# A fused attention and soft-mixture kernel: row 0's omega on another engine, and the last row in another order

## The chip, the cores and the metric

The kernel runs on one core of one Trainium2 chip. A core has five engines with an instruction stream each: TensorE (PE, with its weight loads shown as PEld), VectorE (DVE), ScalarE (ACT), GpSimd (POOL) and SyncE (SP), which here only issues transfers. They meet at semaphores. The metric is the device time of one execution in microseconds (us); lower is better.

## The reference, cut to what matters

The input x is 16 rows (batch entries) of 256 tokens by 128 channels. Each row is layer-normalised, and two results are added to it: a causal linear attention with exponential features, and a soft mixture of experts with 8 x 64 = 512 slots.

```python
def features(x, omega, nodes, weights):              # 16 heads of 8, 2 x 32 features each
    xn = x / max(norm(x), 1e-12)
    arg = clip(einsum('bhtd,rhdm->rbhtm', xn, omega) * sqrt(2 s) - s, -20, 20)
    return exp(arg) / sqrt(M) * sqrt(weights)
# attention, per head: causal sums of k-features x v, and of k-features
out = ctx / max(den, 1e-6)                           # then @ Wout + bout
# experts
logits   = einsum('bsd,etd->bset', rms(xn), rms(slot_embeds))
dispatch = softmax(logits, axis=1)                   # over the tokens
slots    = einsum('bsd,bset->betd', rms(xn), dispatch)
processed = gelu(slots @ w1) @ w2
combine  = softmax(logits, over the 512 slots)
out      = einsum('bnd,bsn->bsd', processed, combine)
```

## The kernel before

The kernel works through 16 rows. Rows 0 and 1, and rows 14 and 15, are written out; rows 2 to 13 run in a hardware loop of six turns with two rows each. Every engine's stream is ordered by hand: a function `row(b, first, nxt, nxt2)` exists once for each engine, `first_row()` replaces it for row 0, and `nxt` and `nxt2` are false where no next (second next) row exists. Work of neighbouring rows is interleaved: in row b's stretch the attention of row b-1 is finished, and the layer norm and the q, k, v of rows b+1 and b+2 are made.

The order of TensorE in a row is: `logits_tokens`, the last two `scores` of the row before (there are eight, 0 to 7, one for each pair of heads), `logits_turned` (the logits transposed), `lump_low` (contexts of the row before, first half), `shift` (subtracts the maxima), `project` 0 and 1 (features' arguments), `slot_sums`, `qkv_product` of the next row, `slots_transposed`, `scores` 0 and 1, `lump_high` (contexts, second half), `scores` 2 and 3, `hidden` (two halves), `project` 2 and 3, `processed_low`, `ctx_transposed`, `processed_high`, `attn_back`, `combine`, `attention_out`, `transposes` of row b+2, `scores` 4 and 5.

The other engines feed it. ScalarE runs `feature_exp` (four in a row, each for two scores), `evac_b` (copies of scores out of PSUM), `ctx_copy`, `dispatch_exp`, `combine_exp`, `slots_high`, the two `gelu` (between two table loads), `proc_copy` (two), `stack_high` and `xt_high`. VectorE runs `token_maximum` (two), `slot_maxima` (L871), `clip` (L830), `slots_norm`, `evac_a`, `ctx_norm`, the layer norm (`ln_stats` L768 to L776), and so on. GpSimd multiplies masks and splits low parts.

The projection needs `omega` scaled by `om_scale` as two half-precision parts: `omega_st` (high) and `omega_lo` (low). On GpSimd, L485 scales `omega_f` in place, L488 casts it to `omega_st`, L490 subtracts for `omega_lo`. Then SP waits for `om_s` = 3, copies partitions of both into `omega_st` with four transfers (L394, L395, counted by `d_dup`), and after these turns the stacked q and k of row 0 by a transposing transfer (`turn_stack`, L362). `project` waits for `d_dup` and for the turned stack (`d_st`). Behind L490 GpSimd has `residual` (L454), `place_v` (L464, four copies) and the low part of w1 (L495).

`zeros(n)` are products of the identity with zeros that nobody reads. PSUM has four pairs of banks: `p_s`, `p_t`, `x01`, `x23`. `home(b, g)` says where the contexts of row b stand: for g = 1 in bank 1 of `x01`, except for the last row.

The last row (row 15) on TensorE ends with `scores` 6 and 7, `attention_out` of row 14, `lump_low`, `lump_high`, `combine` chunks 0 and 1, `ctx_transposed`, `combine` chunks 2 and 3, `attn_back`, `attention_out`.

Of the kernel before, what the change touches and what calls it, by code (L numbers as in the profile page):

```python
# [9 lines left out]
ALU = mybir.AluOpType  # L10
ACT = mybir.ActivationFunctionType
# [82 lines left out]
def build(nc, x, Wqkv, bqkv, Wout, bout, omega, nodes, weights, gamma_x, gamma_slot, slot_embeds,  # L94
          w1, w2, out):
    with ExitStack() as ctx:
# [202 lines left out]
        def home(b, g):  # L299

            if is_row(b, B - 1):
                return (x01, p_s)[g][:, :, 384:512]
            if g == 1:
                return x01[:, 1, 0:256].rearrange("p (j t) -> p j t", j=TILES)
            return p_s[:, :, 384:512]

        def heads_out(b):

            return p_t if is_row(b, B - 1) else x23

        def load_omega(eng):
# [30 lines left out]
        def _(sp):  # L342
# [46 lines left out]
            sp.dma_start(wout_sb[:, :], Wout).then_inc(d_late, 16)  # L389

            sp.wait_ge(om_s, 3)
            for u in range(2):
                o = 64 * u
                sp.dma_start(omega_st[o + 16:o + 32, :, :], omega_st[o:o + 16, :, :]).then_inc(d_dup, 16)  # L394
                sp.dma_start(omega_st[o + 32:o + 48, :, :], omega_lo[o:o + 16, :, :]).then_inc(d_dup, 16)  # L395
            sp.wait_ge(st_zero, 1)
            turn_stack((0, 0))

# [20 lines left out]
        def _(pool):  # L419
# [60 lines left out]

            pool.wait_ge(d_om, 16 * 8)
            pool.wait_ge(f_root, 1)
            for r in range(R):
                v = omega_f[:, :, :].rearrange("p g (h r m) -> p (g h) r m", h=2, r=R)[:, :, r, :]
                last = pool.tensor_scalar(v, v, om_scale[:, r:r + 1], None, ALU.mult)  # L485
            last.then_inc(om_s, 1)
            pool.wait_ge(om_s, 1)
            pool.tensor_copy(omega_st[:, :, :], omega_f[:, :, :]).then_inc(om_s, 1)  # L488
            pool.wait_ge(om_s, 2)
            pool.tensor_tensor(omega_lo[:, :, :], omega_f[:, :, :], omega_st[:, :, :], ALU.subtract).then_inc(om_s, 1)  # L490
            pool.wait_ge(d_bo, 16)
            residual((0, 0))
            place_v((0, 0))
            pool.wait_ge(w1_s, 2)
# [50 lines left out]
        def _(act):  # L545
# [112 lines left out]
            act.wait_ge(f_pos, 1)  # L658
            nc.scalar.activation(coef_ln[:, :], coef_pos[:, :], ACT.Ln).then_inc(f_ln, 1)
            stack_high(b0)  # L660
            nc.scalar.activation(stacked(2), parted(), ACT.Copy).then_inc(stcp_ok, 1)
            act.wait_ge(d_w1, 16)
            nc.scalar.activation(w1_hi[:, :], w1_f[:, :], ACT.Copy, scale=gx_col[:, 0:1]).then_inc(w1_s, 1)
# [4 lines left out]
            def first_row():  # L668
# [20 lines left out]
                proc_copy(b, 1)  # L689
                feature_exp(b, 2)  # L690
                stack_high(b1)
                xt_high(b2)
                feature_exp(b, 3)
# [3 lines left out]
            def row(b, first, nxt, nxt2):  # L697
# [11 lines left out]
                if nxt2:  # L709
                    ln_root(b2)  # L710
                slots_high(b)
                evac_b(b, 0)
                feature_exp(b, 1)
                evac_b(b, 1)
                ctx_copy(bp, 1)
                evac_b(b, 2)
# [10 lines left out]
                nc.scalar.preload_act_table_set(LN_EXP)  # L727
                proc_copy(b, 0)
                proc_copy(b, 1)
                if nxt:  # L730
                    attn_copy(bp)
                feature_exp(b, 2)
                feature_exp(b, 3)
                if nxt2:
                    xt_high(b2)
# [312 lines left out]
        def _(pe):  # L1048
# [84 lines left out]
            def lump_high(b, last):  # L1133

                after(pe, ea_ok, count(b, 6, 6))
                if last:
                    pe.wait_ge(tl_ok, 3)
                    pe.wait_ge(mb_ok, 8 * B - 1)
                else:
                    after(pe, mb_ok, count(b, 8, 8))  # L1140
                    after(pe, slv_ok, count(b, 2, 4))
                context(b, 2)
                context(b, 3)
# [84 lines left out]
            def hidden(b, first, nxt, half):  # L1228
                if half == 0:
                    after(pe, sll_ok, count(b, 1, 1))  # L1230
                    after(pe, slh_ok, count(b, 1, 1))
                elif nxt:
                    after(pe, qkvs_ok, count(b, 1, 2))
                else:
                    after(pe, ec_ok, count(b, 1, 1))
                for m in (2 * half, 2 * half + 1):
                    if m == 1 and not first:
# [58 lines left out]
            def first_row():  # L1296
# [3 lines left out]
                pe.wait_ge(se_l, 1)  # L1300
                logits_tokens(b, True)
                zeros(2)
                logits_turned(b)
                zeros(1)
                shift(b)
# [27 lines left out]
            def row(b, first, nxt, nxt2):  # L1333
# [14 lines left out]
                if nxt:  # L1348
                    qkv_product(b1)
                slots_transposed(b)  # L1350
                scores(b, 0)
                scores(b, 1)
                lump_high(bp, False)
                scores(b, 2)
# [25 lines left out]
            lump_high(last_row, True)  # L1380
            combine(last_row, (0, 1))
            ctx_transposed(last_row)
            combine(last_row, (2, 3))
            attn_back(last_row)
# [27 lines left out]
```

## Time and profile before

| what | value |
|---|---|
| runs | 448.77, 448.81, 450.43 us; median 448.81 us |
| profiled execution, whole time | 450.54 us |
| its span, first to last instruction | 448.8 us (1.74 us lie around it) |
| TensorE busy | 433.7 us, 97% |
| VectorE, ScalarE, GpSimd busy | 348.0 (78%), 318.4 (71%), 189.0 us (42%) |
| granted TensorE clock, mean | 0.991 |

The table is read from the first part of the page and from the runs. TensorE is busy nearly all the time. Row 0 takes about the first 45 us and the last row the last 38 us. The timeline's columns are start (us), duration (us), engine, line, operation, output<-input, shapes and count; in square brackets stands the engine's idle time just before and what ended it.

### The profile page before, as it was taken

The page shows a single profiled execution, that of the slowest core. Times are in us where ns is not written, and L with a number is a line of the kernel's source. Part 1 is how long each engine was busy: PE and PEld are TensorE (multiplying, and loading weights), DVE is VectorE, ACT ScalarE, POOL GpSimd, SP SyncE. Part 2 cuts the span into 40 slices and gives each one's busy share as a digit, 9 for nine tenths or more (in the row PEclk, how much of TensorE's full clock was granted, in tenths as well). Part 3 has the DMA queues.
Part 4 walks back from the last instruction along what each step waited for, and adds up shares of the span by engine and source line. Part 5 has one row for each costly group of instructions (what it writes and reads, how often), then busy time and mean ns, then how long its engine had stood idle before and what let it go on. Part 6 is the DMA issues. An engine that isn't in the chain of part 4 may idle for free.

```text
span 448.8 us, 15775 instructions
## 1 busy us (share of the span) xinstructions
PE 433.7 (97%) x5722; PEld 363.2 (81%) x5722; DVE 348.0 (78%) x872; ACT 318.4 (71%) x529; POOL 189.0 (42%) x281
## 2 busy tenths in 40 slices
PE   6789999999999999999999999999999999999986
PEld 3478788898888889888888988888898888889775
DVE  7967796978778697877969787796978779576643
ACT  4448696876858687685868768586876858676671
POOL 5605554344346434534643443464344346434310
PEclk9889999999999999999999999999999999999999
DMA  4410302030200203020020302012030201103001
GB/s 94 97 31 0 63 9 55 14 60 15 48 24 12 46 12 60 12 47 23 15 44 12 58 12 47 23 19 39 12 58 12 47 12 25 35 1 61 2 1 25
DMA packets 45323, 14.37 MB, mean 32 GB/s; under 512 B 35376, under 2 KB 45168, under 8 KB 45296
## 3 DMA queue, kind: packets, MB, share of 16 engines
q1 hardware_dynamic: 44448, 13.48, 14.6%
q10 hardware_dynamic: 720, 0.53, 0.4%
q8 instruction: 17, 0.28, 0.3%
q0 software_dynamic: 128, 0.01, 0.1%
q14 instruction: 10, 0.08, 0.1%
HBM read 3.44 MB, written 2.10 MB: 12 GB/s over the span
## 4 chain that ended last, share of the span: by engine, by line
PE 92%; DVE 4%; ACT 3%; issue 1%; ACTq 0%; DVEq 0%
PE x L1052 19%; PE p_s L1102 10%; PE p_t L1102 8%; PE x L1217 8%; PE x L1249 7%; PE x L1258 6%; PE x L1270 6%; PE p_s L1115 5%; PE x L1115 5%; PE x L1190 3%; PE p_s L1087 2%; PE x L1201 2%; PE x L1225 2%; PE x L1166 2%; PE p_t L1087 1%; PE x L1209 1%
## 5 line engine op out<-in xcount | busy, mean ns | idle before, releaser
L479 POOL TENSOR_TENSOR s_sb<-s_sb,causal 128x256 f32<-128x256 f32 x96 | 68.3, 733 | 80.9 <-ACT s_sb L582 80.9
L576 ACT ACTIVATE feat<-arg,f_bias 128x1024 f32<-128x1024 f32 x64 | 71.8, 1147 | 8.3 <-DVE arg L830 8.3
L830 DVE TENSOR_SCALAR arg<-p_s,f_low,f_high 128x1024 f32<-128x1024 f32 x32 | 42.9, 1340 | 20.4 <-PE p_s L1087 13.9
L1102 PEld LDWEIGHTS p_s<-feat 64*64 64x64 f32 x1024 | 38.8, 132 | 17.5 <-issue 16.0
L323 POOL TENSOR_TENSOR qk_sq<-qkv 128x512 f32<-128x512 f32 x15 | 15.6, 1040 | 86.7 <-DVE qkv L807 86.7
L1102 PE MATMUL p_s<-feat 64*64 64x256 f32 (+3 forms) x1024 | 49.5, 309 | 1.6 <-ACT feat L576 1.6
L473 POOL TENSOR_TENSOR s_sb<-s_sb,causal 128x512 f32<-128x512 f32 x30 | 37.6, 1276 | 25.1 <-ACT s_sb L588 25.1
L1102 PE MATMUL p_t<-feat 64*64 64x256 f32 (+3 forms) x1024 | 47.2, 299 | 0.3 <-issue 0.3
L1102 PEld LDWEIGHTS p_t<-feat 64*64 64x64 f32 x1024 | 41.2, 133 | 1.9 <-issue 0.4
L830 DVE TENSOR_SCALAR arg<-p_t,f_low,f_high 128x1024 f32<-128x1024 f32 x32 | 42.7, 1336 | 0.0
L1217 PEld LDWEIGHTS x<-xg,disp 128*128 128x128 f32 x256 | 31.3, 199 | 8.2 <-ACT disp L604 8.2
L1217 PE MATMUL x<-xg,disp 128*128 128x129 f32 x256 | 34.5, 289 | 0.7 <-ACT disp L604 0.5
L1249 PEld LDWEIGHTS x<-w_sb,hid_t 128*128 128x128 f32 x256 | 29.8, 191 | 6.6 <-ACT hid_t L616 6.2
L582 ACT ACTIVATE s_sb<-p_s 128x384 f32<-128x384 f32 x48 | 23.5, 490 | 15.0 <-PE p_s L1102 15.0
L1249 PE MATMUL x<-w_sb,hid_t 128*128 128x128 f32 x256 | 32.8, 281 | 0.1
L871 DVE TENSOR_REDUCE maxima<-x 128x2 bf16<-128x512 f32 x32 | 20.6, 685 | 15.9 <-PE x L1190 15.9
L616 ACT ACTIVATE hid_t<-x 128x1024 f32<-128x1024 f32 x32 | 32.7, 1021 | 0.3
L588 ACT ACTIVATE s_sb<-p_s 128x768 f32<-128x768 f32 x15 | 12.2, 813 | 27.6 <-PE p_s L1102 27.6
L1270 PE MATMUL x<-proc,comb_t 128*128 128x129 f32 x256 | 31.5, 275 | 0.0
L1258 PE MATMUL x<-w_sb,hid_t 128*128 128x128 f32 x256 | 31.3, 275 | 0.0
L1258 PEld LDWEIGHTS x<-w_sb,hid_t 128*128 128x128 f32 x256 | 29.8, 192 | 0.4 <-issue 0.4
L1270 PEld LDWEIGHTS x<-proc,comb_t 128*128 128x128 f32 x256 | 29.9, 191 | 0.2 <-issue 0.2
(165 smaller groups left out, 1038.8 us busy)
## 6 DMA issues: line engine op xcount, KB each, us to landing
xin<-in_L_attn_x_dram SPq DMA_DIRECT2D x31, 64.0 KB, 2.3
out_dram<-out_sb SPq DMA_DIRECT2D x31, 64.0 KB, 2.1
se_rows<-n_L_ffn_slot_embeds_dram SPq DMA_DIRECT2D x2, 128.0 KB, 4.6
w_f<-in_L_ffn_w_dram SPq DMA_DIRECT2D x1, 256.0 KB, 4.0
w_sb<-in_L_ffn_w_dram SPq DMA_DIRECT2D x1, 256.0 KB, 3.9
stack_t<-stack SPq DMA_TRANSPOSE x16, 4.3
wqkv_f<-in_L_attn_Wqkv_dram ACTq DMA_DIRECT2D x1, 192.0 KB, 3.9
bqkv_bc<-in_L_attn_bqkv_dram ACTq DMA_DIRECT2D x1, 192.0 KB, 4.9
```

Source lines behind the costliest of these rows:

```text
L473: pool.tensor_tensor(v, v, m, ALU.mult).then_inc(mb_ok, 1)
L479: pool.tensor_tensor(v, v, m, ALU.mult).then_inc(mb_ok, 1)
L576: nc.scalar.activation(feat[:, k:k + 2, :], arg[:, k:k + 2, :], ACT.Exp, bias=f_bias[:, 0:1]).then_inc(fe_ok, 1)
L616: nc.scalar.activation(hid_t[:, 2 * half:2 * half + 2, :], (x01, x23)[half][:, :, :], ACT.Gelu).then_inc(ge_ok, 1)
L830: nc.vector.tensor_scalar(arg[:, k:k + 2, :], (p_s, p_t)[g % 2][:, :, :], f_low[:, 0:1], f_high[:, 0:1], ALU.max, ALU.min).then_inc(cl_ok, 1)
L1052: mm = nc.tensor.matmul(dst, a, w, start=start and i == 0, stop=stop and i == 2, skip_group_check=True)
L1102: mm = nc.tensor.matmul(dst[rows:rows + 64, u, o:o + hi - lo], f[:, T + keys:T + keys + 64], f[:, lo:hi], start=True, stop=True, skip_grou ...
L1115: mm = nc.tensor.matmul(dst[32 * q:32 * q + 32, j, :], vw[:, b[1], kt, QUADS * a + q, :], s_sb[:, p, q % 2, o:o + 128], start=(kt == 0 and ...
L1217: mm = nc.tensor.matmul(x01[:, half, 129 * (c % 2):129 * (c % 2) + 129], disp[:, j, 128 * c:128 * c + 128], xg[:, b[1], j, :], start=(j == ...
L1249: nc.tensor.matmul(x01[:, c // 2, o:o + 128], hid_t[:, m, 128 * c:128 * c + 128], w2_sb[:, m, :], start=(m == 0 and c % 2 == 0), stop=Fals ...
L1258: mm = nc.tensor.matmul(x01[:, c // 2, o:o + 128], hid_t[:, m, 128 * c:128 * c + 128], w2_sb[:, m, :], start=False, stop=(m == 3), skip_gr ...
L1270: mm = nc.tensor.matmul(x23[:, 0, 129 * j:129 * j + 129], comb_t[:, c, 128 * j:128 * j + 128], proc[:, c, :], start=(c == 0 and j == 0), s ...
```

## The change

Six things change.

1. Row 0's omega moves. ScalarE writes the scaled high part `omega_st` straight from `omega_f` (two instructions, one for each r) ahead of `stack_high`, and scales `omega_f` in place (two more) behind the two stack copies. GpSimd keeps the subtraction for `omega_lo`, now behind `residual`, and it waits also for two transfers (`d_dup` 32), since these write `omega_st`. SP copies the high part as soon as it is there, then turns the stack, then copies the low part.
2. Row 0 has three `zeros` in place of two ahead of `logits_turned`, and two in place of one behind it.
3. At row 0's end ScalarE copies the transposed x of row 2 (`xt_high`) ahead of row 1's `stack_high`.
4. In the last row, row 14's second half of the contexts (`lump_high`) is multiplied ahead of `slots_transposed` and not behind `scores` 1. It goes to bank 1 of `x23` and waits for the `combine_exp` that reads that bank. `ctx_copy` of it goes ahead of `slots_high`. `hidden` half 1 waits for that copy.
5. In the last row ScalarE runs `feature_exp` 2 and 3 ahead of the two `proc_copy`.
6. At the very end `ctx_transposed` stands behind one chunk of `combine`, and three chunks follow it.

```diff
@@ home
+            if g == 1 and is_row(b, B - 2):
+                return x23[:, 1, 0:256].rearrange("p (j t) -> p j t", j=TILES)
@@ sync
+            sp.wait_ge(om_s, 1)
+            for u in range(2):
+                o = 64 * u
+                sp.dma_start(omega_st[o + 16:o + 32, :, :], omega_st[o:o + 16, :, :]).then_inc(d_dup, 16)
+            sp.wait_ge(st_zero, 1)
+            turn_stack((0, 0))
             sp.wait_ge(om_s, 3)
             for u in range(2):
                 o = 64 * u
-                sp.dma_start(omega_st[o + 16:o + 32, :, :], omega_st[o:o + 16, :, :]).then_inc(d_dup, 16)
                 sp.dma_start(omega_st[o + 32:o + 48, :, :], omega_lo[o:o + 16, :, :]).then_inc(d_dup, 16)
-            sp.wait_ge(st_zero, 1)
-            turn_stack((0, 0))
@@ gpsimd
-            pool.wait_ge(d_om, 16 * 8)
-            pool.wait_ge(f_root, 1)
-            for r in range(R):
-                v = omega_f[:, :, :].rearrange("p g (h r m) -> p (g h) r m", h=2, r=R)[:, :, r, :]
-                last = pool.tensor_scalar(v, v, om_scale[:, r:r + 1], None, ALU.mult)
-            last.then_inc(om_s, 1)
-            pool.wait_ge(om_s, 1)
-            pool.tensor_copy(omega_st[:, :, :], omega_f[:, :, :]).then_inc(om_s, 1)
-            pool.wait_ge(om_s, 2)
-            pool.tensor_tensor(omega_lo[:, :, :], omega_f[:, :, :], omega_st[:, :, :], ALU.subtract).then_inc(om_s, 1)
             pool.wait_ge(d_bo, 16)
             residual((0, 0))
+            pool.wait_ge(om_s, 2)
+            pool.wait_ge(d_dup, 32)
+            pool.tensor_tensor(omega_lo[:, :, :], omega_f[:, :, :], omega_st[:, :, :], ALU.subtract).then_inc(om_s, 1)
@@ scalar, ahead of row 0
+            act.wait_ge(d_om, 16 * 8)
+            for r in range(R):
+                last = nc.scalar.activation(omega_part(omega_st, r), omega_part(omega_f, r), ACT.Copy,
+                                            scale=om_scale[:, r:r + 1])
+            last.then_inc(om_s, 1)
             stack_high(b0)
             nc.scalar.activation(stacked(2), parted(), ACT.Copy).then_inc(stcp_ok, 1)
+            act.wait_ge(om_s, 1)
+            for r in range(R):
+                last = nc.scalar.activation(omega_part(omega_f, r), omega_part(omega_f, r), ACT.Copy,
+                                            scale=om_scale[:, r:r + 1])
+            last.then_inc(om_s, 1)
@@ scalar, first_row
                 feature_exp(b, 2)
+                xt_high(b2)
                 stack_high(b1)
-                xt_high(b2)
@@ tensor, lump_high
-                    after(pe, slv_ok, count(b, 2, 4))
+                    if is_row(b, B - 2):
+                        pe.wait_ge(ec_ok, B)
+                    else:
+                        after(pe, slv_ok, count(b, 2, 4))
@@ tensor, hidden, second half of the last row
                     after(pe, ec_ok, count(b, 1, 1))
+                    after(pe, cs_ok, count(b, 2, 0))
@@ tensor, first_row
+                zeros(3)
+                logits_turned(b)
                 zeros(2)
-                logits_turned(b)
-                zeros(1)
                 shift(b)
```

The rest of the diff is order, and the built streams show it. Row 0 on ScalarE, from the table load ahead of the q and k roots to the split of w1, before:

```order
L656 ACT_TABLE_LOAD
L548 ACTIVATE small<-small 128x64
L550 ACTIVATE small<-small 128x64
L659 ACTIVATE coef_ln<-coef_pos 128x1
L569 ACTIVATE stack<-qk_n 128x32x16
L661 ACTIVATE stack<-qk_n 128x32x16
L663 ACTIVATE w_hi<-w_f,gx_col 128x512
L665 ACTIVATE w_f<-w_f,gx_col 128x512
```

and now:

```order
L658 ACT_TABLE_LOAD
L550 ACTIVATE small<-small 128x64
L552 ACTIVATE small<-small 128x64
L661 ACTIVATE coef_ln<-coef_pos 128x1
L664 ACTIVATE omega_st<-omega_f,om_scale 128x8x32 x2
L571 ACTIVATE stack<-qk_n 128x32x16
L668 ACTIVATE stack<-qk_n 128x32x16
L671 ACTIVATE omega_f<-omega_f,om_scale 128x8x32 x2
L675 ACTIVATE w_hi<-w_f,gx_col 128x512
L677 ACTIVATE w_f<-w_f,gx_col 128x512
```

Two omega instructions stand ahead of the stack copies and two behind them. GpSimd at the same place, from its last constants to row 1's residual, before:

```order
L446 MEMSET vw 128x4x4 x4
L485 TENSOR_SCALAR omega_f<-omega_f,om_scale 128x8x32 x2
L488 CAST omega_st<-omega_f 128x512
L490 TENSOR_TENSOR omega_lo<-omega_f,omega_st 128x512
L454 TENSOR_TENSOR xres<-xin,bout_bc 128x256
L464 COPY vw<-qkv 128x2x4x8 x4
L495 TENSOR_TENSOR w_lo<-w_f,w_hi 128x512
```

and now:

```order
L455 MEMSET vw 128x4x4 x4
L463 TENSOR_TENSOR xres<-xin,bout_bc 128x256
L494 TENSOR_TENSOR omega_lo<-omega_f,omega_st 128x512
L473 COPY vw<-qkv 128x2x4x8 x4
L497 TENSOR_TENSOR w_lo<-w_f,w_hi 128x512
L463 TENSOR_TENSOR xres<-xin,bout_bc 128x256
```

Three instructions are gone from GpSimd, and the residual passed the subtraction. The last row on ScalarE, from the first features to the last copies of scores, before:

```order
L576 ACTIVATE feat<-arg,f_bias 128x1024
L612 ACTIVATE slot_hi<-x 128x512
L582 ACTIVATE s_sb<-p_s 128x384
L576 ACTIVATE feat<-arg,f_bias 128x1024
L582 ACTIVATE s_sb<-p_t 128x384
L593 ACTIVATE ctx_sb<-x 128x256
L582 ACTIVATE s_sb<-p_s 128x384
L582 ACTIVATE s_sb<-p_t 128x384
L720 ACT_TABLE_LOAD
L616 ACTIVATE hid_t<-x 128x1024 x2
L727 ACT_TABLE_LOAD
L621 ACTIVATE proc<-x 128x2x128 x2
```

(behind them come the two `feat` of L576), and now:

```order
L578 ACTIVATE feat<-arg,f_bias 128x1024
L595 ACTIVATE ctx_sb<-x 128x256
L614 ACTIVATE slot_hi<-x 128x512
L584 ACTIVATE s_sb<-p_s 128x384
L578 ACTIVATE feat<-arg,f_bias 128x1024
L584 ACTIVATE s_sb<-p_t 128x384
L584 ACTIVATE s_sb<-p_s 128x384
L584 ACTIVATE s_sb<-p_t 128x384
L735 ACT_TABLE_LOAD
L618 ACTIVATE hid_t<-x 128x1024 x2
L742 ACT_TABLE_LOAD
L578 ACTIVATE feat<-arg,f_bias 128x1024 x2
```

The context copy is ahead of the slots' copy, and the two features are ahead of the `proc` copies, which now follow. TensorE at the very end, from row 14's output product on, before:

```order
L1166 MATMUL x<-wout_sb,attn_t 128x128 x2
L1115 MATMUL x<-s_sb,vw 32x128 x24
L1115 MATMUL p_s<-s_sb,vw 32x128 x24
L1270 MATMUL x<-proc,comb_t 128x129 x4
L1154 MATMUL p_t<-ident,ctx_sb 128x128 x4
L1270 MATMUL x<-proc,comb_t 128x129 x4
L1160 MATMUL p_t<-ident,attn 128x128 x2
```

and now:

```order
L1187 MATMUL x<-wout_sb,attn_t 128x128 x2
L1133 MATMUL x<-s_sb,vw 32x128 x24
L1133 MATMUL p_s<-s_sb,vw 32x128 x24
L1292 MATMUL x<-proc,comb_t 128x129 x2
L1175 MATMUL p_t<-ident,ctx_sb 128x128 x4
L1292 MATMUL x<-proc,comb_t 128x129 x6
L1181 MATMUL p_t<-ident,attn 128x128 x2
```

The transposes of the contexts (`p_t<-ident,ctx_sb`) stand behind two combine products in place of four.

## Rows read from the trace of the kernel before

**Rows 1.** the page, part 4: the chain that ended last, shares by engine

```profile
PE 92%; DVE 4%; ACT 3%; issue 1%; ACTq 0%; DVEq 0%
```

**Rows 2.** timeline of all engines in the last row

```profile
420.45 0.66 PE L1225 MATMUL x<-ident,slot_v 128*128 128x128 f32 x4 [0.72 <-DVE slot_v L880]
...
422.29 1.14 ACT L576 ACTIVATE feat<-arg,f_bias 128x1024 f32<-128x1024 f32 x1
...
422.45 1.52 PE L1115 MATMUL x<-s_sb,vw 128*32 128x128 f32 x48
...
431.02 1.95 PE L1258 MATMUL x<-w_sb,hid_t 128*128 128x128 f32 x16
...
432.11 0.39 ACT L621 ACTIVATE proc<-x 128x256 f32<-128x256 f32 x1 [1.52 <-PE x L1258]
...
434.57 0.77 PE L1102 MATMUL p_s<-feat 64*64 64x256 f32 x16 [1.60 <-ACT feat L576]
```

**Rows 3.** timeline at the very end

```profile
440.83 1.16 PE L1270 MATMUL x<-proc,comb_t 128*128 128x129 f32 x8
440.97 0.38 ACT L593 ACTIVATE ctx_sb<-p_s 128x256 f32<-128x256 f32 x1 [0.93 <-PE p_s L1115]
...
441.83 0.60 PE L1154 MATMUL p_t<-ident,ctx_sb 128*128 128x128 f32 x4
```

**Rows 4.** timeline of all engines, end of row 0 into row 1

```profile
42.96 1.34 DVE L830 TENSOR_SCALAR arg<-p_t,f_low,f_high 128x1024 f32<-128x1024 f32 x1
43.06 0.38 PE L1063 MATMUL x<-ident,xg 128*128 128x128 f32 x2
...
44.17 0.63 ACT L569 ACTIVATE stack<-qk_n 128x512 f16<-128x512 f32 x1 [1.28 <-POOL qk_n L328]
...
45.64 0.47 PE L1052 MATMUL x<-se_hi,xt_hi 128*128 128x512 f32 x1 [0.46 <-issue]
...
46.74 2.00 SPq L362 DMA_TRANSPOSE stack_t<-stack  x1
...
51.92 0.39 PE L1087 MATMUL p_s<-stack_t,omega_st 64*128 64x512 f16 x2
```

**Rows 5.** timeline of VectorE in row 0

```profile
14.48 0.92 DVE L758 SCALAR_TENSOR_TENSOR small<-small 128x64 f32<-128x64 f32 x1 [0.20 <-ACT small L550]
...
18.10 0.69 DVE L336 TENSOR_TENSOR stack<-qk_n,stack 128x512 f16<-128x512 f32 x1 [0.22 <-ACT stack L569]
...
19.45 0.15 DVE L962 TENSOR_TENSOR f_bias<-coef_ln,node_c 128x1 f32<-128x1 f32 x1
...
20.38 0.82 DVE L775 TENSOR_SCALAR small<-mv 128x2 f32<-128x2 f32 x1
```

**Rows 6.** timeline of GpSimd in row 0

```profile
14.17 1.15 POOL L490 TENSOR_TENSOR omega_lo<-omega_f,omega_st 128x512 f16<-128x512 f32 x1
...
15.96 0.77 POOL L464 COPY vw<-qkv 128x64 f32<-128x64 f32 x4
19.90 1.27 POOL L495 TENSOR_TENSOR w_lo<-w_f,w_hi 128x512 fp32r<-128x512 f32 x1 [3.17 <-ACT w_f L665]
```

**Rows 7.** DMA issues: out<-in, queue, operation, count, KB each, us from issue to landing

```profile
stack_t<-stack SPq DMA_TRANSPOSE x16, 4.3
...
omega_st<-omega_st SPq DMA_DIRECT2D x2, 16.0 KB, 1.8
```

**Rows 8.** timeline of VectorE, a little step of the same kind later

```profile
42.19 0.21 DVE L758 SCALAR_TENSOR_TENSOR small<-small 128x64 f32<-128x64 f32 x1
```

**Rows 9.** timeline of ScalarE in row 0

```profile
17.30 0.63 ACT L569 ACTIVATE stack<-qk_n 128x512 f16<-128x512 f32 x1 [2.76 <-DVE qk_n L328]
```

**Rows 10.** timeline of TensorE in row 0

```profile
16.82 1.45 PE L1279 MATMUL p_s<-s_sb,ident 128*128 128x384 f32 x4
```

**Rows 11.** windows of TensorE in row 0: stretch, busy (instructions), clock, DMA share, GB/s

```profile
20.80:24.20 3.40, 1.58 (x15) 1.00 0.81 162
24.30:27.50 3.20, 3.20 (x16) 0.50 0.14 41
```

More of the change, by code:

```diff
@@ L309, in heads_out, with omega_part @@
             return p_t if is_row(b, B - 1) else x23
+        def omega_part(t, r):
+            return t[:, :, :].rearrange("p g (h r m) -> p (g h) r m", h=2, r=R)[:, :, r, :]
         def load_omega(eng):
@@ L710, in row @@
                     ln_root(b2)
+                if not nxt:
+                    ctx_copy(bp, 1)
                 slots_high(b)
@@ L714, in row @@
                 evac_b(b, 1)
-                ctx_copy(bp, 1)
+                if nxt:
+                    ctx_copy(bp, 1)
                 evac_b(b, 2)
@@ L727, in row @@
                 nc.scalar.preload_act_table_set(LN_EXP)
-                proc_copy(b, 0)
-                proc_copy(b, 1)
                 if nxt:
+                    proc_copy(b, 0)
+                    proc_copy(b, 1)
                     attn_copy(bp)
@@ L733, in row @@
                 feature_exp(b, 3)
+                if not nxt:
+                    proc_copy(b, 0)
+                    proc_copy(b, 1)
                 if nxt2:
@@ L1349, in row @@
                     qkv_product(b1)
+                else:
+                    lump_high(bp, False)
                 slots_transposed(b)
@@ L1352, in row @@
                 scores(b, 1)
-                lump_high(bp, False)
+                if nxt:
+                    lump_high(bp, False)
                 scores(b, 2)
@@ L1380, in _ @@
             lump_high(last_row, True)
-            combine(last_row, (0, 1))
+            combine(last_row, (0,))
             ctx_transposed(last_row)
-            combine(last_row, (2, 3))
+            combine(last_row, (1, 2, 3))
             attn_back(last_row)
```

## The prediction

> **What bounds the kernel now.** I read the chain of waits first: 92% of the span lies on TensorE [rows 1], so an edit pays only where TensorE waits, or where it works at its lower clock. I then went through the timeline at the places that the change touches. In the last row TensorE waits 0.72 us for the normalised slots at 420.45 and 1.60 us for the features at 434.57 [rows 2]. At the very end it turns the contexts only at 441.83, though their copy was done at 441.35 [rows 3]. At row 0's end it waits 0.46 us ahead of row 1's logits at 45.64 [rows 4]. In row 0's start the chain runs through VectorE: small steps that take many times their length, such as L758 at 14.48 (0.92 us) and L775 at 20.38 (0.82 us) [rows 5]. The first ends at 15.40, where GpSimd's L490 had just ended (15.32); the second at 21.20, where L495 had (21.17) [rows 6].
>
> The sum is made against the profiled execution, 450.54 us with 1.74 us outside the span. The three runs are 448.77, 448.81 and 450.43, so that execution agrees with the longest; I come back to the difference below.
>
> **Part 1, features ahead of the copies in the last row.** TensorE ends `processed_high` at 432.97 (431.02 + 1.95) and waits until 434.57 [rows 2]: ScalarE first made its two copies, of which the second needs the end of `processed_high`, and only then the first feature (1.14 us, as at 422.29). It had been idle for 1.52 us ahead of the first copy at 432.11, from 430.59 on. Moved into that gap, the two features end at about 432.9. Their arguments are there by then: the two clips (1.34 us each [rows 4]) follow the projections, which stand ahead of `processed_low`. So the scores can start when `processed_high` ends: up to 1.60 us gained. The copies follow at 432.9 to 433.7. Behind them stands the copy of scores 4, which can't start before those scores end at about 433.8, so the cover holds, and the copies' reader is the combination, 6 us later.
>
> **Part 2, contexts ahead of the slots in the last row.** `lump_high` takes 1.45 to 1.52 us. Started in the gap at 419.73 (420.45 - 0.72), it ends at about 421.2, and `slots_transposed` and scores 0 come 0.73 us later. Behind scores 1 it is gone, so TensorE alone would gain 0.72 us. But scores 2 need the second feature, which ScalarE computes behind its copy of scores 0: from 422.29 to 423.43 now, and 0.73 later then, to 424.16 [rows 2]. Now scores 2 start at about 423.97 (422.45 + 1.52). The gap is not closed but moved: TensorE waits behind scores 1 instead. Price between 0 (scores 0 come only 0.5 later, since TensorE's durations overlap) and 0.25 us lost; I take 0.15. Nothing else is queued behind the new wait for `combine_exp`, which ends a microsecond earlier. Parts 1 and 2: 1.60 - 0.15 = 1.45.
>
> **Part 3, combination 1 to 3.** Four products ahead of the turn take 1.16 us from 440.83; two take half, to 441.41. The copy is done at 441.35 (440.97 + 0.38) [rows 3]. The turn can start at about 441.45 in place of 441.83. From there VectorE's norm, the turn of the result, its copy, the output product and the last sum follow one another. The six products behind the turn end by 443.4, before the transposed result is asked for. I take 0.35 (0.25 to 0.4).
>
> **Part 4, `xt_high` ahead of `stack_high`.** The transposes end at 43.44 (43.06 + 0.38), but the copy stands behind `stack_high`, which itself waited for GpSimd until 44.17 [rows 4]. Ahead of it, a copy of this size (0.38 [rows 3]) ends at 43.85, before `stack_high` could start, so `stack_high` loses nothing. VectorE's low part then follows its clip (ends 44.30), and TensorE's wait of 0.46 us goes. Next in line is the turned stack of row 1: issued at 46.74 [rows 4]; with 4.3 us to landing [rows 7] it is there at 51.04, against a projection that moves from 51.92 to 51.45. The gain stays: 0.47 (0.2 if that landing came late).
>
> **Part 5, omega on ScalarE.** What goes from GpSimd frees VectorE at 14.48: a step that took 0.92 takes 0.21 alone [rows 8], so the three steps end at about 15.2 and the 0.69 us multiply behind them at about 16.0 in place of 17.3. ScalarE's first two omega instructions (0.38 each, as copies of that size) lie in its idle 2.76 us ahead of 17.30 [rows 9] and end at about 15.3; they cost nothing. SP's two transfers behind them land 1.8 us after issue [rows 7], by 17.7. The two stack copies (up to 0.63 each) run from 16.05 to 17.2, the second pair of omega instructions to 17.8 or 18.0. So GpSimd's subtraction starts at about 17.9 and, at 1.15 us [rows 6], ends at about 19.1.
>
> Where does VectorE stand then? `stack_low` moves 0.9 us forward, to about 17.2. L962, which reads two operands from SBUF as L758 does, stands 1.35 us behind it (18.10 to 19.45), so it arrives at about 18.5, in the middle of the subtraction, and waits until 19.1. L775 stands 0.93 us behind L962 [rows 5]: about 20.0. But GpSimd's L495 follows the subtraction after 0.77 us of copies, at about 19.85, nearly its old place (19.90), and takes 1.27 us [rows 6]. So L775 is blocked again, until about 21.1 in place of 21.20. The forecast for part 5 is 0.1 us (from 0.3 lost, if the subtraction starts 0.4 later, to the rival's 1.0): the gain of 1.2 us at 16.0 is taken back by the same subtraction, standing later.
>
> The Trainium skill, page "SBUF — State Buffer", section "Who interferes with whom", says that a VectorE instruction with two SBUF inputs, or in a two-port mode, and a GpSimd instruction that reads SBUF exclude each other, and that issue order decides which is blocked. By that rule L962 is behind the subtraction and L775 behind L495, which is the 0.1 above; a count that only takes away the old blocking would give some 1.1 for this part and 445.4 in all.
>
> **Part 6, zero products.** Two took 1.45 us [rows 10], so one more costs 0.73: the logits' transposes start at 19.0, not at the 18.5 that VectorE would allow. The cover is VectorE, which takes up the maxima only at 21.1; the second, behind the transposes, ends at 21.4, before the shift (22.4). Cost nothing; without the cover 0.4. What they may change is the clock. Between 20.8 and 24.2 TensorE was busy for 1.58 of 3.40 us; then the granted clock fell to 0.50, that is 1.2 GHz, and stayed there at 24.3 to 27.5 [rows 11]. Those 3.2 to 3.4 us at the half level hold 1.6 or 1.7 us lost, which is the distance between 450.54 and 448.81. I therefore read the median as an execution without that fall. The extra products put about 0.7 us of work into the stretch before it, so the fall should be rarer; against the median this gains nothing.
>
> **Sum.** 1.45 + 0.35 + 0.47 + 0.1 = 2.37 us. Against the median: 448.81 - 2.37 = 446.4. From the profiled execution it is 448.2 with the fall and about 446.5 without. Without the fall is the forecast.
>
> **The rivals.**
> A. VectorE slips ahead of GpSimd in row 0: L962 ahead of the subtraction (if that starts after 18.5), or L775 ahead of L495 (20.0 against 19.85, a margin of 0.15 us). Then the maxima start 1.1 us earlier, of which the second pair of zero products, ending at 21.4, leaves 1.0: 445.4. For it: the small margin. Against: both margins are on GpSimd's side.
> B. The fall of the clock is still there in most executions: 446.4 + 1.6 = 448.0. For it: about 1 us of idle is left ahead of the shift, and half of the executions shown seem to have had it.
> C. The moved features don't do what they are for: the table load or the clip ends later than I think, or scores 4 wait for something else that I don't see, and the wait of 1.60 stays: 448.0.
> D. Slower than before: the low parts of omega. Their two transfers now stand behind the turning transfer on SP, issued at about 20.0 and 20.7, and row 0's first projection (about 26.4 without the fall of the clock) waits for all four. Each microsecond that they land after 26.4 costs one; from about 28.8 on the gain of 2.4 is gone, and a landing at 30 gives 450.0. Against it: 1.8 us to landing for the same shape and 4.3 for the transfer ahead [rows 7], so about 24.3 at worst.
>
> **How the numbers follow.** Forecast 0.60, at 445.9 to 447.0; A 0.20; B 0.12; C 0.04; D 0.04. What a measurement can tell from no change here is about 0.5%, 2.24 us, or 446.57. The forecast's 446.4 is close to that line, so I split it 0.42 faster and 0.18 the same; A is faster; B and C are the same; D is slower. Faster 0.62, same 0.34, slower 0.04. The range goes from A with a little more in the last row (445.2) to B (448.1) and leaves out D and the tails.
>
> **What would show it.** Part 1: scores 4 follow `processed_high` without a wait. Part 2: no wait ahead of `slots_transposed`, and a new one of 0.7 to 1.2 us ahead of scores 2. Part 3: the last turn 0.4 us closer to the copy. Part 4: row 1's logits directly behind scores 5. Part 5: L962 long in place of L758, L775 still long, and the maxima at 21.0 to 21.2; if they start near 20.1, A is right. Part 6: a granted clock of 1.00 from 24 to 28. If the last row's scores 4 still wait over a microsecond, or the projection at 26 waits for `d_dup`, the prediction is wrong.

## Result and profile after

| what | before | after |
|---|---|---|
| median of 17 executions each | 448.88 us | 448.15 us |
| lowest to highest | 448.77 to 450.59 us | 446.51 to 450.92 us |
| profiled execution, span | 450.54, 448.8 us | 448.38, 446.6 us |
| mean granted clock there | 0.991 | 0.992 |

The medians differ by 0.73 us (a ratio of 0.9984), where 2.4 us were forecast. The ratio on record, which is not that of the medians, is 0.9975, with an interval of 0.9963 to 0.9986. But profile against profile the gain is 2.16 us, close to the sum of 2.37. The executions explain both. Before, 13 of 17 lie at 448.77 to 448.98 and 4 at 450.43 to 450.59. After, 6 lie at 446.51 to 447.47 (median 446.81) and 11 at 448.01 to 450.92. Both profiled executions belong to the upper group, and both show the fall of TensorE's clock in row 0. Within the lower group the gain is 2.04 us (448.85 to 446.81). What took the rest is that the upper group now holds most executions, so that the median lies in it.

The chain of waits still lies on TensorE, as in [rows 1]:

```profile
PE 93%; DVE 3%; ACT 2%; issue 1%; DVEq 0%; ACTq 0%
```

TensorE in the last row of the changed kernel (beside [rows 2]):

```profile
417.15 2.05 PE L1238 MATMUL x<-xg,disp 128*128 128x129 f32 x16
419.13 1.52 PE L1133 MATMUL x<-s_sb,vw 128*32 128x128 f32 x48
420.58 0.66 PE L1246 MATMUL x<-ident,slot_v 128*128 128x128 f32 x4
421.17 0.77 PE L1120 MATMUL p_s<-feat 64*64 64x256 f32 x16
...
423.81 0.77 PE L1120 MATMUL p_s<-feat 64*64 64x256 f32 x16 [1.33 <-ACT feat L578]
...
430.93 1.95 PE L1280 MATMUL x<-w_sb,hid_t 128*128 128x128 f32 x16
432.81 0.77 PE L1120 MATMUL p_s<-feat 64*64 64x256 f32 x16
```

ScalarE there:

```profile
422.43 1.14 ACT L578 ACTIVATE feat<-arg,f_bias 128x1024 f32<-128x1024 f32 x1
...
430.51 2.19 ACT L578 ACTIVATE feat<-arg,f_bias 128x1024 f32<-128x1024 f32 x2
432.61 0.70 ACT L623 ACTIVATE proc<-x 128x256 f32<-128x256 f32 x2
```

The 1.60 us ahead of scores 4 are gone: they follow `processed_high` at 432.81 with no wait. The 0.72 us ahead of the slots are gone too, but a wait of 1.33 us stands ahead of scores 2, where 0.7 to 1.2 were forecast.

The very end (beside [rows 3]), all engines:

```profile
439.08 0.71 PE L1292 MATMUL x<-proc,comb_t 128*128 128x129 f32 x4
439.21 0.38 ACT L595 ACTIVATE ctx_sb<-p_s 128x256 f32<-128x256 f32 x1 [0.93 <-PE p_s L1133]
439.65 0.66 PE L1175 MATMUL p_t<-ident,ctx_sb 128*128 128x128 f32 x4
```

The turn follows the copy's end (439.59) by 0.06 us; it was 0.48. TensorE at row 0's end (beside [rows 4]):

```profile
45.13 0.50 PE L1070 MATMUL x<-se_hi,xt_hi 128*128 128x512 f32 x1
...
51.44 0.39 PE L1105 MATMUL p_s<-stack_t,omega_st 64*128 64x512 f16 x2
```

The wait of 0.46 ahead of the logits is gone, and the projection is 0.48 earlier. VectorE in row 0 (beside [rows 5]):

```profile
14.48 0.22 DVE L776 SCALAR_TENSOR_TENSOR small<-small 128x64 f32<-128x64 f32 x1 [0.20 <-ACT small L552]
...
18.31 0.98 DVE L980 TENSOR_TENSOR f_bias<-coef_ln,node_c 128x1 f32<-128x1 f32 x1
...
20.07 1.16 DVE L793 TENSOR_SCALAR small<-mv 128x2 f32<-128x2 f32 x1
...
21.21 1.27 DVE L889 TENSOR_REDUCE maxima<-x 128x2 bf16<-128x512 f32 x2
```

GpSimd there (beside [rows 6]):

```profile
18.11 1.16 POOL L494 TENSOR_TENSOR omega_lo<-omega_f,omega_st 128x512 f16<-128x512 f32 x1 [4.91 <-ACT omega_f L671]
...
19.94 1.26 POOL L497 TENSOR_TENSOR w_lo<-w_f,w_hi 128x512 fp32r<-128x512 f32 x1
```

The first little step is free (0.22), `f_bias` takes 0.98 in place of 0.15 and ends 0.02 us behind GpSimd's subtraction, and L793 (L775 before) takes 1.16 and ends 0.03 us behind L497. The maxima start at 21.21, where they started at 21.18 before. TensorE in the same stretch:

```profile
16.85 2.10 PE L1301 MATMUL p_s<-s_sb,ident 128*128 128x384 f32 x6
18.78 1.04 PE L1211 MATMUL x<-ident,log_sb 128*128 128x128 f32 x8
19.66 1.46 PE L1301 MATMUL p_s<-s_sb,ident 128*128 128x384 f32 x4
22.54 0.62 PE L1222 MATMUL x<-neg_ident,maxima 128*128 128x128 bf16 x8 [1.43 <-DVE maxima L889]
```

and its windows (beside [rows 11]; stretch, busy and count of PE, PEld, DVE, ACT and POOL, clock, DMA share, GB/s):

```profile
20.80:24.20 3.40, 1.46 (x14) 0.85 (x13) 3.04 (x11) 1.64 (x5) 1.08 (x2) 1.00 0.44 99
24.30:27.50 3.20, 3.20 (x16) 3.20 (x16) 1.02 (x3) 1.06 (x2) 0.00 (x0) 0.51 0.15 41
```

TensorE takes up the turned logits 0.68 us earlier than before (19.46), is done with the products behind them at 21.12, and then waits 1.43 us for maxima that come no earlier. The clock falls to its lower level, 1.2 GHz, at about 24.3, as before.

### The profile page after: what moved, and what is told of

The parts are those of the page before. It is cut to its first block, busy times and chain, and to the rows that moved or that the text cites. A ratio compares the mean times of both kernels' runs of the same rounds, so it can differ in the third digit from the quotient of the medians.

```text
span 446.6 us, 15786 instructions
## 1 busy us (share of the span) xinstructions
PE 434.6 (97%) x5726; PEld 363.9 (81%) x5726; DVE 348.6 (78%) x872; ACT 320.1 (72%) x533; POOL 186.4 (42%) x278
## 4 chain that ended last, share of the span: by engine, by line
PE 93%; DVE 3%; ACT 2%; issue 1%; DVEq 0%; ACTq 0%
PE x L1070 19%; PE p_s L1120 10%; PE p_t L1120 8%; PE x L1238 8%; PE x L1271 7%; PE x L1280 6%; PE x L1292 6%; PE x L1133 5%; PE p_s L1133 5%; PE x L1211 3%; PE p_s L1105 2%; PE x L1222 2%; PE x L1246 2%; PE x L1187 2%; PE p_t L1105 1%; PE x L1230 1%
```

## Experiments

Two theories stood at the start. T1: all gains are there, and what is missing is the fall in row 0, which more executions have than before through what parts 5 and 6 changed. T2: the new wait of 1.33 us in the last row costs it. The group of an execution is read from its time; that the fall makes the difference is seen only in the profiled executions. There it holds throughout: the profiles of before, after, e1 and e2 have the fall and lie in the upper group, and the other ten have neither. Differences between sets are sure to about 0.1 us: the lower group of before has its median at 448.78 to 448.85 in all four.

**e1: part 2 alone undone** (shown is TensorE's order; the bank, the copy and the waits go back with it).

```diff
-                else:
-                    lump_high(bp, False)
                 slots_transposed(b)
                 scores(b, 0)
                 scores(b, 1)
-                if nxt:
-                    lump_high(bp, False)
+                lump_high(bp, False)
```

> The changed kernel with part 2 undone: lump_high of row 14 behind scores 1, in x01, its copy in the old place. Theory T1 (the dear fall of TensorE's clock sits in row 0, at 24 to 28 us, where the profiled execution of the changed kernel has it): the runs still spread from 446.6 to 448.6 with a median near 448.1, 0.1 lower at best. Theory T2 (the dear fall sits in the last row, in the new wait of 1.33 us ahead of scores 2 at 423.8): that wait is gone, so few runs lie above 447.5 and the median is 446.5 to 446.8. In the profile both expect the wait ahead of scores 2 gone and the one of 0.7 us ahead of slots_transposed back.

448.05 us, ratio 0.9961 (0.9944 to 0.9977). Four of nine executions lie at 446.31 to 446.95, five at 448.05 to 448.47. The two groups stay without the new wait, so T2 falls; the upper group lies 0.1 us lower, the lower one 0.4.

**e2: parts 5 and 6 undone**: GpSimd makes omega as before, SP copies all of it ahead of the turn, and the zero products are 2 and 1 (the diff is cut: ScalarE's four omega instructions and SP's new order go too).

```diff
@@ gpsimd
+            for r in range(R):
+                last = pool.tensor_scalar(v, v, om_scale[:, r:r + 1], None, ALU.mult)
...
+            pool.tensor_copy(omega_st[:, :, :], omega_f[:, :, :]).then_inc(om_s, 1)
@@ tensor
-                zeros(3)
+                zeros(2)
                 logits_turned(b)
-                zeros(2)
+                zeros(1)
```

> The changed kernel with parts 5 and 6 undone: omega on GpSimd and two and one zero products, as before. T1: row 0 is that of the kernel before, so about a quarter of the runs is dear and the median is 446.7 (448.88 less the 2.2 us that the profiles show at row 0's end and in the last row). T2: the last row is unchanged, so half of the runs stay near 448.2 and the median is 447.5 to 448.3.

446.87 us, ratio 0.9947 (0.993 to 0.9963). Five of six at 446.63 to 447.00, one at 448.42. With row 0 as it was, the median is 1.3 us below that of the whole change, as T1 says. Six executions alone say little of a share; e5 and e6 below take it up.

**e3: more zero products.**

```diff
                 logits_turned(b)
-                zeros(2)
+                zeros(4)
                 shift(b)
+                zeros(1)
```

> The changed kernel with four zero products behind logits_turned in place of two, and one more behind the shift, so that TensorE hardly idles between 16.9 and 24.1 us. T1: the fall at 24 to 28 us is gone from all runs; median 446.6 to 446.9 (the product behind the shift may cost 0.2). T2: median still 448.2.

447.56 us, ratio 0.9962 (0.9949 to 0.9975). No span is above 446.0 us, and the profiled one has a granted clock of 1.00 from 20 to 29: the fall is gone. The median is still 0.7 us above the highest that T1 gave. Four executions have 2.4 to 2.9 us outside the span, where 1.7 or 1.8 is usual; why is open. And spans of 444.9 to 446.0 are a little long. One reason stands in the profile: the next little step of VectorE, L794 (0.15 us in after), ends with GpSimd's residual and takes 0.77, so that the shift starts only at 22.88.

```profile
20.86 0.77 DVE L794 TENSOR_SCALAR small<-mv 128x2 f32<-128x2 f32 x1
...
20.88 0.72 POOL L463 TENSOR_TENSOR xres<-xin,bout_bc 128x256 f32<-128x256 f32 x1
```

The same happens in the profile of e1 (0.77 for L789, the same step; shift at 23.27), whose row 0 is that of after. So the changed kernel's maxima come 0.7 us later in some executions than in the profiled one of after. How often is not shown.

**e4: GpSimd's subtraction for w_lo waits until VectorE has passed row 1's statistics.**

```diff
             pool.wait_ge(w1_s, 2)
+            pool.wait_ge(ln_s, 6)
             pool.tensor_tensor(w1_lo[:, :], w1_f[:, :], w1_hi[:, :].bitcast(F32), ALU.subtract)
```

> The changed kernel with one more wait on GpSimd: the low part of w1 only after VectorE's statistics of row 1 (ln_s 6), so that it can't block L793 (1.16 us at 20.07). Theory of part 5 (GpSimd's subtraction blocks VectorE): L793 takes under 0.3 us, the maxima start at 20.1 to 20.3 in place of 21.21, the shift at 21.3 to 21.5 in place of 22.54, and the cheap runs fall by 1.0 to 1.1 to 445.6. Rival (the maxima wait for something else): no change, 446.7. T1 adds that the idle ahead of the shift shrinks to under 0.4 us, so the dear fall is gone too and the median is 445.6; T2 keeps half of the runs dear, median 446.5 to 447.2.

445.89 us (445.63 to 446.02), ratio 0.9924 (0.9907 to 0.994). VectorE in its row 0:

```profile
18.34 0.97 DVE L981 TENSOR_TENSOR f_bias<-coef_ln,node_c 128x1 f32<-128x1 f32 x1
...
20.10 0.17 DVE L794 TENSOR_SCALAR small<-mv 128x2 f32<-128x2 f32 x1
20.35 0.17 DVE L795 TENSOR_SCALAR small<-mv 128x2 f32<-128x2 f32 x1
20.43 1.28 DVE L890 TENSOR_REDUCE maxima<-x 128x2 bf16<-128x512 f32 x2
```

The step of 1.16 us takes 0.17, the maxima start 0.78 us earlier, TensorE waits 0.62 us ahead of the shift in place of 1.43, and no execution has the fall. `f_bias` is still held up (0.97). Against the lower group of after, one line of waiting on the engine that was in the way gives 0.92 us (446.81 - 445.89).

**e5: part 6 alone undone** (of e2's diff, the lines of TensorE), and **e6: part 5 alone undone** (the lines of the other engines).

> Part 6 alone undone: 2 zero products ahead of logits_turned and 1 behind it, omega still on ScalarE. Theory X (the added zero products of part 6 are what makes the fall of TensorE's clock in row 0 more frequent): as with parts 5 and 6 undone, most executions without the fall, median about 446.8. Theory Y (part 5, which lets logits_turned start at 18.8 instead of 19.5 and so lengthens what is idle ahead of the shift, makes it more frequent): with fewer products the idle stretch ahead of the shift grows from 1.43 to about 2.1 us, most executions have the fall, median 448.0 to 448.5.

> Part 5 alone undone: omega scaled, rounded and subtracted on GpSimd as before, with the 3 and 2 zero products of part 6 kept. logits_turned is back at about 19.5 and the 4 products behind it end near 21.8, so 0.7 us is idle ahead of the shift. Theory X (added products make the fall more frequent): most executions with the fall, median about 448. Theory Y (part 5's earlier logits_turned makes it more frequent): few or none with the fall, median 446.5 to 446.9.

e5: 448.11 us, ratio 0.9978 (0.9965 to 0.999); 2 of 12 executions at 446.45 and 446.79, ten at 447.63 to 448.72. e6: 446.73 us, ratio 0.9947 (0.9928 to 0.9965); five of six at 446.54 to 446.77, and one at 447.61 whose span (444.8) is no longer than theirs. TensorE ahead of the shift in e5:

```profile
19.16 0.81 PE L1301 MATMUL p_s<-s_sb,ident 128*128 128x384 f32 x2
22.51 0.62 PE L1222 MATMUL x<-neg_ident,maxima 128*128 128x128 bf16 x8 [2.54 <-DVE maxima L889]
```

and in e6:

```profile
20.40 1.46 PE L1295 MATMUL p_s<-s_sb,ident 128*128 128x384 f32 x4
22.51 0.62 PE L1216 MATMUL x<-neg_ident,maxima 128*128 128x128 bf16 x8 [0.66 <-DVE maxima L883]
```

Theory X falls, Y stands: part 5 makes the fall frequent. With part 5 and no more than part 6's products the upper group holds 26 of 38 executions (after, e1, e5), without part 5 18 of 77 (before, e2, e6). That part 6 by itself makes it rarer fits e6's none of 6, which is too few to show it against 17 of 65. The shift starts at 22.51 in both profiles; part 5 moves TensorE's earlier work away from it. Over all kernels (with e7 to e12 below), the wait ahead of the shift in the one profile of each and the executions in the upper group:

| kernel | wait ahead of the shift | in the upper group |
|---|---|---|
| e7, e4, e6, e8 | 0.57, 0.62, 0.66, 0.83 us | none of 23 |
| e12 | 0.19 us | none of 5 |
| e9, e10, e11 | 1.10 us each | none of 18 |
| e3 | 1.20 us | none of 12 |
| before, e2 | 1.30 us | 17 of 65, 1 of 6 |
| after | 1.43 us | 11 of 17 |
| e1 | 2.00 us | 5 of 9 |
| e5 | 2.54 us | 10 of 12 |

Before has 4 of 17, 4 of 20, 3 of 17 and 6 of 11 in its four sets. The shares are firmer than the waits: one profile stands for each kernel, and kernels with the same row 0 differ by 0.5 us in it (after and e1; e7 and e9 to e11). Not every execution is settled. Three of the eleven of after (448.01, 448.27, 448.27) have a mean clock of 0.996, like most of its lower group, and four of e3 (spans of 445.8 to 446.0, clock 0.994 or 0.995) lie close to the shortest of e5's ten (445.9 to 447.0, 0.990 to 0.994).

**e7: e4 with part 2 undone**, and **e8: e4's wait with parts 5 and 6 undone.**

> The changed kernel with GpSimd's subtraction for w_lo held back until row 1's statistics are done, and with part 2 undone. If the two gains lie in different stretches (row 0 and the last row) they add: 445.89 less 0.3 to 0.44, so 445.4 to 445.6, without the fall. If lump_high ahead of the slots is worth something once row 0 is quicker, 445.9 or more.

> Parts 5 and 6 undone, and GpSimd's subtraction for w_lo held back until row 1's statistics are done. VectorE's L787 (0.81 in the kernel with parts 5 and 6 undone, 0.15 where it is not held up) no longer waits: maxima some 0.7 us earlier. If part 5 is worth what it was forecast to be where nothing holds it up, this is slower than the changed kernel with the same hold (445.89) by 0.1 to 1.0 us: 446.0 to 446.9; if row 0's edits are worth nothing either way, 445.8 to 446.0.

e7: 445.54 us (445.48 to 445.59), ratio 0.9917 (0.9897 to 0.9937): part 2 costs 0.35 us. e8: 446.34 us, ratio 0.9935 (0.9917 to 0.9952): where w_lo holds nothing up, parts 5 and 6 are worth 0.45 us (446.34 - 445.89).

**e9, e10, e11: parts 1, 3 and 4 undone, each alone, in e7**, whose executions lie within 0.11 us.

```diff
@@ e9, scalar
+                proc_copy(b, 0)
+                proc_copy(b, 1)
                 if nxt:
-                    proc_copy(b, 0)
-                    proc_copy(b, 1)
                     attn_copy(bp)
                 feature_exp(b, 2)
                 feature_exp(b, 3)
-                if not nxt:
-                    proc_copy(b, 0)
-                    proc_copy(b, 1)
@@ e10, tensor
-            combine(last_row, (0,))
+            combine(last_row, (0, 1))
             ctx_transposed(last_row)
-            combine(last_row, (1, 2, 3))
+            combine(last_row, (2, 3))
@@ e11, scalar
-                xt_high(b2)
                 stack_high(b1)
+                xt_high(b2)
```

> The kernel with w_lo held back and part 2 undone (445.54), with part 1 undone too: in the last row the proc copies stand ahead of the features again. If part 1 is worth what its term of the sum says (the wait of 1.60 ahead of the scores of the fifth tile), 447.1. If only the shorter wait measured in the changed kernel beside part 2 counts (1.23 + 0.44 less the loss = 1.2 to 1.7), 446.7 to 447.2. If the moved features do nothing (rival C), 445.5 to 445.7.

> The same kernel (445.54) with part 3 undone: combine (0, 1), ctx turn, combine (2, 3) at the very end. By its term of the sum 0.35 more, 445.9. If the end is set by another wait there, 445.5.

> The same kernel (445.54) with part 4 undone: stack_high ahead of xt_high. By its term of the sum 0.47 more, 446.0. If a later wait of TensorE's takes the 0.48 back, 445.5.

e9: 447.13 us, ratio 0.9939 (0.992 to 0.9958): 1.59 us more. Its scores 4 wait as before:

```profile
431.65 0.77 PE L1113 MATMUL p_s<-feat 64*64 64x256 f32 x16 [1.60 <-ACT feat L577]
```

e10: 445.86 us, ratio 0.9911 (0.9892 to 0.9929), and e11: 445.86 us, ratio 0.991 (0.9892 to 0.9929): 0.32 us more each. e11 spreads over 445.48 to 446.16, so its 0.32 is the least certain of the three. Its two shortest executions (445.48 and 445.72) ran with a mean clock of 1.00, which none of e7's did; the other four have a median of 446.00, 0.46 more. In its trace the wait of 0.46 is back.

**e12: in e7, the subtraction for omega_lo waits like that for w_lo.**

```diff
             residual((0, 0))
-            pool.wait_ge(om_s, 2)
-            pool.wait_ge(d_dup, 32)
-            pool.tensor_tensor(omega_lo[:, :, :], ...)
             place_v((0, 0))
+            pool.wait_ge(ln_s, 6)
+            pool.wait_ge(om_s, 2)
+            pool.wait_ge(d_dup, 32)
+            pool.tensor_tensor(omega_lo[:, :, :], ...)
             pool.wait_ge(w1_s, 2)
-            pool.wait_ge(ln_s, 6)
```

> The same kernel (445.54) with GpSimd's subtraction for omega_lo held back like that for w_lo, behind row 1's statistics. If it is this subtraction that holds up VectorE's f_bias (0.93 there), f_bias takes 0.15 and the maxima start up to 0.5 earlier, where the logits are turned by then: 445.0 to 445.3. If the low parts of omega then land after TensorE wants them (project at 25.6), or the two subtractions hold up VectorE's short operations behind the maxima, 445.5 or more.

444.60 us (444.39 to 444.82), ratio 0.9884 (0.9863 to 0.9905). Six of the eleven executions of before in this set lie in the upper group; against the 448.85 of before's lower group it is 0.9905. It beats both kernels by over 3.5 us. VectorE in its row 0:

```profile
18.24 0.15 DVE L976 TENSOR_TENSOR f_bias<-coef_ln,node_c 128x1 f32<-128x1 f32 x1
...
19.41 0.17 DVE L790 TENSOR_SCALAR small<-mv 128x2 f32<-128x2 f32 x1
19.49 1.28 DVE L885 TENSOR_REDUCE maxima<-x 128x2 bf16<-128x512 f32 x2
20.69 0.15 DVE L772 SCALAR_TENSOR_TENSOR small<-small 128x4 f32<-128x4 f32 x1
20.88 1.19 DVE L774 TENSOR_TENSOR small<-small 128x4 f32<-128x4 f32 x1
```

and GpSimd there:

```profile
19.66 1.16 POOL L494 TENSOR_TENSOR omega_lo<-omega_f,omega_st 128x512 f16<-128x512 f32 x1 [5.74 <-DVE small L790]
20.77 1.27 POOL L496 TENSOR_TENSOR w_lo<-w_f,w_hi 128x512 fp32r<-128x512 f32 x1
```

`f_bias` takes 0.15, and the maxima run at their usual 1.28 us beside the subtraction. L774 is held up now (1.19), but its result isn't on the way to the shift, which starts at 20.83, 0.99 us earlier than in e7 (21.82). This profile began 0.2 us ahead of e7's already at the maxima's logits (18.11 against 18.32), so the medians' 0.94 is the number to keep (in e11's profile, with the row 0 of e7, the shift starts at 21.74). The transfers of omega's low parts were issued at 20.85, and the projection took up at 24.71 with no wait.

## Why the prediction was wrong

Parts 1, 3, 4 and 5 came as described and part 2 with a larger price. What failed is part 6 and, with it, the step from the sum to the median.

| part | forecast | in the trace of after | undone alone |
|---|---|---|---|
| 1 | 1.60 | wait of 1.60 gone | 1.59 |
| 2 | -0.15 | -0.44 | -0.35 |
| 3 | 0.35 | 0.42 | 0.32 |
| 4 | 0.47 | 0.48 | 0.32 |
| 5 | 0.1 | -0.03 | -0.08 (e6's 446.73 - 446.81, lower groups) |

**The step that failed is part 6's: "The extra products put about 0.7 us of work into the stretch before it, so the fall should be rarer".** Rival B came (448.0 against 448.15), for which I gave 0.12, since "Without the fall is the forecast". The working was at fault, not only the chance. By the prediction's own times the second block of zero products ends at 21.4, against 21.21 before: of the 0.7 us, only 0.2 lay in the stretch behind 20.8. The rest filled the gap ahead of `logits_turned`. And with part 5 in place the logits' transposes started at 18.78, not at the 19.0 I took, so the block ended at 21.12 and TensorE was busy for 1.46 us there where it had been busy for 1.58. I counted part 5 as worth nothing because the maxima stay where they are, and did not follow what it does to the engine that waits for them: it ends its work sooner and idles longer. That part 5 makes the fall frequent is shown by e5 and e6 (10 of 12 and none of 6); that it is gone where the shift comes earlier, by e4, e7 and e9 to e12 (none of 34), and where more products fill the stretch, by e3. By which path part 5 does it is argued from the profiles: TensorE ends its work sooner, and in e1 and e3 the maxima also came later. Reading the median of before as an execution without the fall was right (48 of 65). Carrying that to the changed kernel was not.

**Part 2 was mis-sized.** The slots come late enough that the second feature starts 5.28 us behind the start of `slot_sums` (422.43 - 417.15) in place of 4.61 (422.29 - 417.68): 0.67 later, near the 0.73 forecast. I set its end against the start of scores 2 as if they could start at that moment. But they start 0.24 us behind a feature's end (423.81 against 423.57), so the slack was 0.23 and not 0.54: 0.44 lost, outside the bounds of 0 to 0.25. e7 gives 0.35. (That distance is not fixed: scores 4 before started 0.14 us behind their feature, 434.57 against 434.43.)

**Part 5 held in its mechanism.** L980 (L962 before) and L793 (L775 before) each ended with GpSimd's subtraction, as forecast; with the subtractions held back (e4, e12) they take 0.15 and 0.17. In e12 the hold-up moves to L774, which ends 0.03 us behind the later subtraction. The Trainium skill, page "SBUF — State Buffer", section "Who interferes with whom", lets issue order decide who is blocked. The rows of after agree: GpSimd's subtractions start at 18.11 and 19.94, the steps that they hold up at 18.31 and 20.07. In e3 L794 is recorded 0.02 us ahead of the residual that it ends with, so at such a margin the recorded starts don't tell the order. The forecast of 0.1 against -0.03 is within its bounds. Rival A, VectorE ahead of GpSimd at the second step, is what e4 builds: 445.89, where A gave 445.4 with part 2 at -0.15.

**Parts 1, 3 and 4** paid as worked out, part 4 perhaps less (0.32, or 0.46 by e11's other four executions). With part 2 as measured the first four give 1.88 us (1.59 + 0.32 + 0.32 - 0.35), against 2.04 between the lower groups. Rivals C and D did not come: the wait of 1.60 is gone, and no projection waited for `d_dup`.

## What to carry over

When an edit speeds up work that doesn't decide, follow the engine that consumes it: it may only idle longer before the wait that stays, and on TensorE that can cost the clock. Where executions fall into two groups, forecast the share of each group in the changed kernel, not only the shift of both. Where a small VectorE step takes many times its length and ends with a GpSimd instruction, holding that instruction back until VectorE has passed its critical steps can be worth more than moving work off GpSimd.

## What was not expected of the hardware

The share of executions with the fall is itself a result: from 17 of 65 to 11 of 17, where the two profiles show waits only 0.13 us apart. And a single execution can escape: e5's profiled one waited longest (2.54 us) and kept its clock at 1.00 from 20.8 to 27.5. The executions differ before any edit acts. TensorE's first eight zero products, the same code in all kernels, took 5.46 us in the profile of after:

```profile
1.50 5.46 PE L1301 MATMUL p_s<-s_sb,ident 128*128 128x384 f32 x8 [1.50 <-POOL ident L431]
```

and 4.48 in that of e5:

```profile
1.50 4.48 PE L1301 MATMUL p_s<-s_sb,ident 128*128 128x384 f32 x8 [1.50 <-POOL ident L431]
```

An earlier fall of the clock stands elsewhere too. Windows of after (columns as above):

```profile
7.00:10.00 3.00, 1.73 (x8) 1.20 (x8) 2.24 (x12) 2.17 (x10) 0.12 (x3) 1.00 0.35 63
10.00:12.00 2.00, 1.25 (x5) 1.25 (x6) 1.90 (x7) 1.06 (x4) 0.00 (x0) 0.67 0.65 158
12.00:14.00 2.00, 2.00 (x4) 1.01 (x4) 1.93 (x5) 1.97 (x3) 0.89 (x1) 0.50 0.52 158
```

and of e5:

```profile
7.00:10.00 3.00, 1.76 (x6) 1.56 (x7) 2.23 (x12) 1.98 (x8) 0.12 (x3) 0.71 0.38 64
10.00:12.00 2.00, 2.00 (x8) 1.54 (x8) 1.90 (x7) 1.09 (x4) 0.00 (x0) 0.58 0.53 160
12.00:14.00 2.00, 2.00 (x8) 1.14 (x6) 1.93 (x5) 1.97 (x3) 1.11 (x1) 1.00 0.50 151
```

In after the clock is low in the stretch that ends at 14; in e5 it falls ahead of 10 and is back at 1.00 by 12. In e3 it stays at 1.00 from 7 to 29. So the falls have a place that differs from execution to execution, and an idle stretch costs the clock in some of them and not in others. In eight of the fourteen profiles the first products took 5.46 us. Among these the fall at 24 is there in the four with waits of 1.30 to 2.00 us (before, e2, after, e1) and missing in the four with 0.57 to 0.83 (e7, e4, e6, e8). In the other six they took 4.30 to 5.09 us, and none of those has the fall, whatever the wait. The Trainium skill, page "TensorE: Matmul & The Clock Gate", section "What's actually happening", says that the watch on TensorE's activity runs freely and does not restart with a kernel, so that the point of the change at its start depends on where the first product lands. These profiles agree: the same first products took 4.30 us in e3, 4.48 in e5 and 5.46 in after. That this also settles which executions have the fall at 24 fits the fourteen profiles, but no run here tests it.
